# Each engine's program written out twice behind a block count: one branch in place of eight

**Trace summary.** One profiled execution on the slowest core, in us unless ns is written; L12 is line 12 of the kernel. 1 busy time (PEld: TensorE's weight loads), 2 busy tenths in 40 slices (PEclk: granted clock), 3 DMA queues, 4 the chain that ended last, 5 costly groups with the idle time before them and its releaser, 6 DMA issues.

```text
span 640.0 us, 13698 instructions
## 1 busy us (share of the span) xinstructions
PE 575.3 (90%) x5804; PEld 429.8 (67%) x5806; DVE 353.6 (55%) x680; ACT 279.9 (44%) x490; POOL 117.7 (18%) x124
## 2 busy tenths in 40 slices
PE   4988987999999889999998989999898979999856
PEld 1566655798776556888776657987665547997624
DVE  5895443457554444476544445575554443663687
ACT  0255343634255325523444436342553536445523
POOL 4242100012233100011413000122312000343010
PEclk9999997999999998999999999999999978999978
DMA  8700010020500200100501100104000100000000
GB/s 336 319 2 34 2 68 3 3 67 2 197 4 2 99 4 1 31 39 1 198 2 35 68 4 3 67 1 193 7 2 6 63 3 3 2 1 2 2 1 33
DMA packets 4691, 30.49 MB, mean 48 GB/s; under 512 B 1153, under 2 KB 1665, under 8 KB 2818
## 3 DMA queue, kind: packets, MB, share of 16 engines
q1 hardware_dynamic: 4610, 29.35, 12.2%
HBM read 28.82 MB, written 0.52 MB: 46 GB/s over the span
## 4 chain that ended last, share of the span: by engine, by line
PE 76%; DVE 10%; ACT 7%; issue 4%; DMA 1%; POOL 1%; POOLq 0%; SPq 0%; DVEq 0%
PE psD L326 17%; PE QD L622 12%; PE psD L635 9%; PE QD L408 7%; PE QD L443 4%; ACT PTR L1237 3%; PE QD L436 3%; PE QD L394 3%; PE psD L320 3%; DVE AQ L1774 2%; PE QD L431 2%; PE psD L463 2%; PE psD L359 2%; PE psD L484 2%; PE psD L470 2%
## 5 line engine op out<-in xcount | busy, mean ns | idle before, releaser
L1237 ACT ACTIVATE PTR<-QD 128x2048 f32<-128x2048 f32 x40 | 75.1, 1878 | 43.7 <-PE QD L436 22.1
L2447 POOL TENSOR_TENSOR rstd<-ms,mhalf 128x2 f32<-128x2 f32 x26 | 19.9, 764 | 292.5 <-DVE ms L1700 291.2
L326 PE MATMUL psD<-WAB,hT 128*128 128x256 f32 (+1 forms) x216 | 69.7, 464 | 2.2 <-DVE hT L1715 2.2
L622 PE MATMUL QD<-HH,WFH 128*128 128x256 f32 x224 | 67.5, 301 | 3.3 <-DVE WFL L1875 3.3
L1774 DVE TENSOR_REDUCE AQ<-QD 128x8 f32<-128x2048 f32 (+1 forms) x24 | 55.0, 2291 | 27.0 <-PE QD L408 27.0
L1875 DVE TENSOR_TENSOR WFL<-WC,WFH 128x512 fp32r<-128x512 f32 x64 | 48.0, 755 | 33.8 <-ACT WFH L1282 33.7
L1771 DVE TENSOR_REDUCE AQ<-QD 128x16 f32<-128x2048 f32 x16 | 36.7, 2293 | 53.2 <-PE QD L408 53.2
L622 PE MATMUL QD<-HL,WFH 128*128 128x256 f32 x224 | 63.4, 283 | 0.0
L622 PE MATMUL QD<-HH,WFL 128*128 128x256 f32 x224 | 63.4, 283 | 0.0
L635 PE MATMUL psD<-WC,HID 128*128 128x256 f32 x256 | 58.2, 381 | 0.0
L326 PEld LDWEIGHTS psD<-WAB,hT 128*128 128x128 f32 x216 | 39.7, 195 | 20.9 <-issue 14.1
(11 more groups left out here) (172 smaller groups left out, 1036.0 us busy)
## 6 DMA issues: line engine op xcount, KB each, us to landing
WC<-in_wc SPq DMA_DIRECT2D x4, 3072.0 KB, 11.3
WAB<-in_wa SPq DMA_DIRECT2D x4, 1024.0 KB, 5.0
WAB<-in_wb SPq DMA_DIRECT2D x4, 1024.0 KB, 4.9
WF<-in_wf SPq DMA_DIRECT2D x1, 3072.0 KB, 22.4
bias<-in_bias SPq DMA_DIRECT2D x4, 512.0 KB, 3.8
WAB<-in_wt SPq DMA_DIRECT2D x1, 1024.0 KB, 4.9
X<-in_x SPq DMA_DIRECT2D x2, 256.0 KB, 2.8
out_x<-X SPq DMA_DIRECT2D x4, 128.0 KB, 1.7
```

The source lines that it names most:

```text
L326: mm = pe.matmul(bank(l, use)[:, col:col + n], lhs(k), rhs(k), start=(k == 0), stop=(k == KT - 1))
L622: mm = pe.matmul(S[:, w * L:(w + 1) * L], wp[:, m, :], hp[:, k, :], start=(k == 0 and j == 0), stop=(k == KT - 1 and j == 2))
L1237: nc.scalar.activation(PTR[:, r % 2, :], QD[:, :], ACT.Exp, scale=SCALE).then_inc(t_exp, 1)
```

**Old kernel.**

| what | before |
|---|---|
| time, median of 3 | 640.14 us (639.63 to 642.19) |
| profiled execution: its time, its span | 642.88 us, 640.0 us |
| TensorE matmuls busy | 575.3 us, 90% of the span |
| VectorE busy | 353.6 us, 55% |
| ScalarE busy | 279.9 us, 44% |
| GpSimd busy | 117.7 us, 18% |
| mean granted TensorE clock | 0.971 |
| chain that ended last: PE, DVE, ACT, issue | 76%, 10%, 7%, 4% |
| waits of "PEld QD L394 <- issue" | 17.6 us in 20, longest 3.7 |

**Task.**

```python
j = jnp.arange(S)                                     # S = 4096, LOOKBACK = 128
allowed = (j[None, None, :] <= seg_ids[:, :, None]) & (j[None, None, :] > seg_ids[:, :, None] - LOOKBACK)
cross_bias = jnp.where(allowed, 0.0, NEG)[:, None]
for l in range(N_LAYERS):                             # 4
    h = rmsnorm(x, n1[l])
    q, k, v = jnp.split(h @ Wqkv[l].T + bqkv[l], 3, axis=-1)
    ...
    x = x + merge_heads(sdpa(q, k, v, causal_bias)) @ Wo[l].T + bo[l]
    h2 = rmsnorm(x, n2[l])
    qc = split_heads(h2 @ Wq_c[l].T, H)
    kc, vc = jnp.split(memory @ Wkv_c[l].T, 2, axis=-1)   # memory: the context
    x = x + merge_heads(sdpa(qc, kc, vc, cross_bias)) @ Wo_c[l].T
    h3 = rmsnorm(x, n3[l])
    x = x + jax.nn.silu(h3 @ Wg[l].T) * (h3 @ Wu[l].T) @ Wd[l].T
```

**Patch.** On the four compute engines everything behind the load of `nb` becomes a function `rest(further)`. It is called twice under one branch, `rest(False)` for `nb < 1` and `rest(True)` otherwise, and the calls of `all_blocks` stand only in the second copy, without a branch of their own. The bookkeeping of the program that writes the instructions (which bank comes next, and the like) is set back between the copies. The queue of the loads (`sp`) keeps its eight branches. The body of the loop is unchanged apart from its indentation. On TensorE:

```diff
             def all_blocks(l, b):
                 before = list(uses)[-DBANKS:]
                 read = quad_reads(range(4))
-                with pe.If(nb > 0):
-                    with pe.Fori(0, nb) as j:
-                        c = pe.snap((l * B + b) * nb + j)
...
-                        pe.wait_ge(g_out, c + 1)
+                with pe.Fori(0, nb) as j:
+                    c = pe.snap((l * B + b) * nb + j)
...
+                    pe.wait_ge(g_out, c + 1)
...
-            def layer(l):
+            def layer(l, further):
...
                 outputs_T(l, 7)
-                all_blocks(l, 0)
+                if further:
+                    all_blocks(l, 0)
                 scores(l, 9)
...
                 outputs_T(l, 9)
-                all_blocks(l, 1)
+                if further:
+                    all_blocks(l, 1)
                 gate_up(l, 0, 5)
...
             nb = pe.value_load(NB[0:1, 0:1], min_val=0, max_val=NBLK)
-            outputs_T(0, 7)
-            all_blocks(0, 0)
-            scores(0, 9)
...
-            quantised_down(3)
+            def rest(further):
+                outputs_T(0, 7)
+                if further:
+                    all_blocks(0, 0)
+                scores(0, 9)
...
+                for l in range(1, NL - 1):
+                    layer(l, further)
...
+                quantised_down(3)
+
+            uses_so_far, quad_so_far = dict(uses), list(quad_use)
+            with pe.If(nb < 1):
+                rest(False)
+            with pe.Else():
+                uses.clear()
+                uses.update(uses_so_far)
+                quad_use[:] = quad_so_far
+                rest(True)
```

More of the change, by code:

```diff
@@ new lines, in all_blocks @@
+                with pe.Fori(0, nb) as j:
+                    c = pe.snap((l * B + b) * nb + j)
+                    for use in before:
+                        pe.wait_ge(*emptied(*use))
+                    for s, v in read:
+                        pe.wait_ge(s, v)
+                    pe.wait_ge(g_ct_ld, c * 16 + 16)
+                    for k in range(KT):
+                        mm = pe.matmul(psD[0][:, :], CTg[:, k, :], Wkv[:, k, :], start=(k == 0), stop=(k == KT - 1))
+                    mm.then_inc(g_kv_full, 1)
+                    pe.wait_ge(g_kv_set, c + 1)
+                    for s in range(4):
+                        mm = pe.transpose(psD[1][:, s * P:(s + 1) * P], block_of(b, 0, 1, s), ident)
+                    mm.then_inc(g_kt_full, 1)
+                    pe.wait_ge(g_kt_set, c + 1)
+                    pe.wait_ge(g_mask, c + 1)
+                    for i in range(NGRP + 2):
+                        if i < NGRP:
+                            q, r = GRP[i]
+                            if i >= 2:
+                                pe.wait_ge(g_exp, c * NGRP + i - 1)
+                            S = quad[i % 2]
+                            pe.matmul(S.rearrange("p (s k) -> p s k", s=4), identB[:, :],
+                                      maskG[:, q, :].unsqueeze(1).broadcast_to([P, 4, P]), start=True, stop=False,
+                                      skip_group_check=True)
+                            for s in range(4):
+                                mm = pe.matmul(S[:, s * P:(s + 1) * P], QKT[b][rows(r), s, q * P:(q + 1) * P],
+                                               QKT[b][rows(r), s, L:L + P], start=False, stop=True,
+                                               skip_group_check=True)
+                            mm.then_inc(g_s_full, 1)
+                        if 1 <= i <= NGRP:
+                            n = i - 1
+                            pe.wait_ge(g_exp, c * NGRP + n + 1)
+                            if n >= 2:
+                                pe.wait_ge(g_t_copied, c * NGRP + n - 1)
+                            for s in range(4):
+                                mm = pe.transpose(psD[2 + n % 2][:, s * P:(s + 1) * P],
+                                                  Pr[:, n % 3, s * P:(s + 1) * P], ident)
+                            mm.then_inc(g_t_full, 1)
+                        if i >= 2:
+                            n = i - 2
+                            q, r = GRP[n]
+                            pe.wait_ge(g_t_copied, c * NGRP + n + 1)
+                            for s in range(4):
+                                h = SG_H * s + r
+                                mm = pe.matmul(quad[2][:, q * D + h * HD:q * D + (h + 1) * HD],
+                                               PT[:, n % 3, s * P:(s + 1) * P], VA[b][:, 0, h, 0:HD],
+                                               start=(n == 0 and s == 0), stop=True, skip_group_check=True)
+                            mm.then_inc(g_pv_done, 1)
+                    pe.wait_ge(g_out, c + 1)
@@ L1021, in _ @@
[L1021 to L1037, removed]
@@ L1677, in _, with rest @@
-            quantised_gates(3, 1)
-            scale_hidden(2)
-            scale_hidden(3)
+            def rest(further):
+                if further:
+                    all_blocks(0, 0)
+                copy_oT(0, 0, "coT0")
+                query_max_strips(0, 8)
+                split_high(0, 2)
+                squares(0, 2, 0)
+                exp(0, 8)
+                query_max_strips(0, 9)
+                exp(0, 9)
+                strip_outputs(0, 8)
+                split_high(0, 3)
+                silu_table()
+                split_high(0, 4)
+                gate(0, 0, 0)
+                gate(0, 0, 1)
+                gate(0, 0, 2)
+                strip_outputs(0, 9)
+                split_high(0, 5)
+                gate(0, 0, 3)
+                split_high(0, 6)
+                gate(0, 0, 4)
+                split_high(0, 7)
+                if further:
+                    all_blocks(0, 1)
+                split_high(0, 8)
+                copy_oT(0, 1, "coT1")
+                gate(0, 0, 5)
+                split_high(0, 9)
+                gate(0, 0, 6)
+                squares(0, 2, 1)
+                gate(0, 0, 7)
+                split_high(0, 10)
+                squares(1, 0, 0)
+                split_high(0, 11)
+                split_high(0, 12)
+                gate(0, 1, 0)
+                split_high(0, 13)
+                gate(0, 1, 1)
+                split_high(0, 14)
+                gate(0, 1, 2)
+                gate(0, 1, 3)
+                split_high(0, 15)
+                gate(0, 1, 4)
+                gate(0, 1, 5)
+                gate(0, 1, 6)
+                self_strips(1, 0, 0, 1)
+                self_strips(1, 0, 0, 0)
+                gate(0, 1, 7)
+                exp_table()
+                self_strips(1, 0, 1, 0)
+                query_max_strips(1, 0)
+                squares(1, 0, 1)
+                self_strips(1, 0, 1, 1)
+                exp(1, 0)
+                query_max_strips(1, 1)
+                strip_outputs(1, 0)
+                exp(1, 1)
+                query_max_strips(1, 2)
+                exp(1, 2)
+                self_strips(1, 1, 0, 0)
+                for l in range(1, NL - 1):
+                    layer(l, further)
+                sum_abs(0)
+                sum_abs(1)
+                sum_abs(2)
+                self_strips(NL - 1, 1, 0, 1)
+                strip_outputs(NL - 1, 1)
+                self_strips(NL - 1, 1, 1, 0)
+                strip_outputs(NL - 1, 2)
+                self_strips(NL - 1, 1, 1, 1)
+                query_max_strips(NL - 1, 3)
+                copy_oT(NL - 1, 0, "oT0")
+                split_high(NL - 1, 0)
+                exp(NL - 1, 3)
+                sum_abs(3)
+                squares(NL - 1, 1, 0)
+                query_max_strips(NL - 1, 4)
+                strip_outputs(NL - 1, 3)
+                split_high(NL - 1, 1)
+                key_strips(NL - 1, 0)
+                query_max_strips(NL - 1, 5)
+                exp(NL - 1, 4)
+                sum_abs(4)
+                exp(NL - 1, 5)
+                sum_abs(5)
+                query_strips(NL - 1, 0, 0)
+                strip_outputs(NL - 1, 4)
+                strip_outputs(NL - 1, 5)
+                query_strips(NL - 1, 0, 1)
+                copy_oT(NL - 1, 1, "oT1")
+                query_max_strips(NL - 1, 6)
+                squares(NL - 1, 1, 1)
+                exp(NL - 1, 6)
+                sum_abs(6)
+                query_max_strips(NL - 1, 7)
+                exp(NL - 1, 7)
+                sum_abs(7)
+                key_strips(NL - 1, 1)
+                strip_outputs(NL - 1, 6)
+                query_strips(NL - 1, 1, 0)
+                strip_outputs(NL - 1, 7)
+                query_strips(NL - 1, 1, 1)
+                if further:
+                    all_blocks(NL - 1, 0)
+                copy_oT(NL - 1, 0, "coT0")
+                query_max_strips(NL - 1, 8)
+                split_high(NL - 1, 2)
+                squares(NL - 1, 2, 0)
+                exp(NL - 1, 8)
+                sum_abs(8)
+                query_max_strips(NL - 1, 9)
+                exp(NL - 1, 9)
```

(397 more changed lines are left out.)

986 lines of the change are left out of this document (262 added, 724 removed).

**Estimate beforehand.** TensorE was taken to set the pace round the cross attention. 640.1 us less 14.7 (7.4 stalls, 4.4 slow clock, 2.9 second branches) plus 1 at the end made 626.4; predicted 626.5 us, between 621 and 635.

**Effect.** Faster: a run takes 3.1% less time than it did.

The kernel after takes 620.59 us (619.67 to 622.11, four runs) against 640.26 us beside it: 19.7 us less, a ratio of 0.969 with the 95% interval 0.966 to 0.972. The profiled execution took 619.67 us with a span of 617.9 us. TensorE's matmuls are busy 11.2 us less (575.3 before), for the same matmuls; the other engines' busy times are the same within 0.4 us.

The account below looks back on a forecast made before the run.

Parts of the forecast that it names:

- the main part: At each layer's first branch, between output transposes and next scores, TensorE stalls fetching code behind a taken jump; 7.4 us.
- the clock term: Matmuls after the first-branch stalls run slowly under a lowered granted clock: twice 0.84 and three times 0.92, 4.4 us.
- The stalls: Before the next scores, TensorE's three stalls of 2.96, 2.10 and 3.46 us shrink to about 0.4 each, saving 7.4 us.
- The second branches: At a layer's second branch TensorE waits 1.48 us for a weight's low half, through ScalarE's and VectorE's jumps; two layers, 2.9 us.
- The end: At the program's end, a jump of about 3 us behind VectorE's last instruction outlasts the store, costing perhaps 1 us.
- The way to a slower kernel: Ordinary fetch misses fall elsewhere in straight code, while choosing branch and last jump cost 3 us more: 643 us; slower 0.03.

**Why the prediction was too cautious.**

**The cause.** The prediction named the right mechanism for the main part: TensorE stalls where it jumps over the unused loop, and the granted clock falls at the stalls, though not at each of them. The runs show the stalls to be TensorE's own. With TensorE's branches put back alone the kernel took 639.86 us, with TensorE alone written out twice 620.31 us, and with all branches kept but only one instruction to jump over 619.12 us, against 637.52 us for the kernel before on that chip. So the gain of 17 to 20 us is TensorE's own, and it comes from the length of what is skipped, not from branching: TensorE's eight branches took up to 3.84 us (median 2.53) over the long loop and 0.20 to 0.34 us over one instruction. That the stall is the wait for code to be loaded, as the prediction read it, fits the trace. At all six waits of 1.0 us or more at a branch in the kernel before, the load of a 16 KB block of instructions began 1.0 to 1.5 us into the branch and landed 1.3 to 1.7 us before TensorE went on, and the whole kernel loads 58 such blocks, against 49 with TensorE written out twice. What TensorE does between the landing and its next matmul the trace does not show.

**The size of the clock term, the step that failed.** The prediction took 4.4 us for the slow clock, counting only the first four matmuls and the 32 behind them after the stalls. In the pair of profiles, from the transposes in front of the first branch to the next scores, the matmuls of the three layers with long stalls were busy 8.4 us longer before than after (2.8, 2.9 and 2.7), for the same work. The slow stretch went on over the next transposes and projections (1.11 and 1.06 us for groups that take 0.66 and 0.60 after). Matmul busy time as a whole fell by 11.2 us (575.3 to 564.1). Of that 1.6 us stood in layer 3, 12.9 us behind the end of the last long stall, where two groups took 3.82 us instead of 2.19; it cannot be counted as a gain of the change, as the first copy run alone, without any branch, had the same two groups slow (3.81 us). The remaining 1.2 us is spread over the other stages. Nor is the term fixed: with TensorE's branches put back, stalls of 1.96 and 2.99 us passed with the granted clock at 1.00, and only one of 3.27 us had 0.58 behind it. The profiled execution of the kernel before had a mean granted clock of 0.971, lower than any of the 13 executions of the same kernel on the other chip (0.976 to 0.987), so this pair of profiles probably shows more of the slow clock than is usual; the medians are 19.7 us apart, the two spans 22.1. What decides whether the clock falls at a stall was not shown. Where the clock does fall, the slow matmuls have to be summed until the durations are back at their fast values, not over the first rows.

**The stalls.** The prediction counted 7.4 us at the first branches, leaving 0.38 us in each layer for VectorE's reduce and taking nothing from the third layer. The trace before holds 9.9 us (2.96, 2.10, 0.38 and 1.02, 3.46), and 9.5 us of it is gone: the trace after has 0.13 us at these places in three layers and nothing in layer 1, where the stall stood behind three of the four matmuls. The stall of 1.02 us in the third layer stood one group further on, behind the scores, and was missed.

**The second branches.** 2.9 us was the right size (waits of 1.48 and 1.40 us are gone), but the cause was wrong, so the size was right by luck: it was laid on ScalarE's and VectorE's jumps, because the profile named a low half of a weight as releaser. The VectorE operation it named ended at 124.54 us, 0.12 us before the products went on. In the kernel after the same operation starts at 118.10 us, when these products have been running since 117.18 us, so they never depended on it. With those engines freed of their branches and TensorE's put back, the wait was still 1.28 us, then put down to issue. It was TensorE's own jump: the record of that branch runs 3.50 us and ends 0.2 us before the products go on, and its first 2.3 us are hidden, as TensorE's matmuls ran on until 123.18 us.

**The end.** 1 us was forecast for the last jump; the traces show 0.5 to 1.3 us. It was laid on a jump of about 3 us, and VectorE's next instruction does start 2.8 us behind its jump over the second copy. The way to a slower kernel, fetch stalls that merely move into the straight code, did not come about: the two longest issue waits left in the chain, 1.61 and 2.33 us, stood there before too (1.60 and 2.33).

Together: 12.4 us of stalls were removed, of which some is now spent waiting for other engines, so that TensorE's idle time as a whole fell by 10.9 us (64.7 to 53.8); with 11.2 us of busy time that is the 22.1 us between the two spans. The prediction of 626.5 us had 10.3 of the 12.4 us of stalls, and 4.4 of the 8.4 us of the clock.

**What to carry to other kernels.**

In this kernel the cost of a branch over rarely used code went with the length of the code that TensorE jumps over. A long unused body in the program of TensorE, which sets the pace, left it idle for 1.0 to 3.5 us at six of its eight jumps, and with a body of one instruction the next matmuls followed after 0.12 us at the first branch. The jumps of ScalarE and VectorE over their own, shorter, bodies took 0.045 and 0.063 us and cost nothing either. Behind its jump over the whole second copy, though, VectorE's next instruction started only 2.8 us later. From what length on a jump is dear was not measured. Move the unused body out of the way of the pacing engine, here by a second copy of its program, chosen once. When TensorE's stalls are priced, look in the windows whether the granted clock falls at them, and count the slow matmuls over the full stretch: here they were 8.4 us beside 12.4 us of stalls.

**What was not expected of the hardware.**

The granted clock fell at a stall in one execution and not at a like one in another: a stall of 2.10 us within the scores of layer 1 left a granted clock of 0.57 over 237 to 245 us in the kernel before, 1.96 us in the same place left 1.00 with TensorE's branches put back. The clock also fell at the same two groups of layer 3 in a kernel without any branch. And a second copy that is not run does not show in the time: TensorE's program written out twice took 620.31 us and the first copy alone 620.37 us, on the same chip.
